# A graph network on one core: half of a table's copy moved from the sort of the edges into the counting ahead of it

### Which function is being tuned?

```python
h = jnp.maximum(_layernorm(x, axis=-1), 0.0)      # x: (50000, 128)
x = x + two_sage_convolutions(h, edge_index, ...)  # means of h[src] over the edges of each dst
h = jnp.maximum(_layernorm(x, axis=-1), 0.0)
x = x + edge_weighted_messages(h, edge_index, edge_attr_50, ...)
h = jnp.maximum(_layernorm(x, axis=-1), 0.0)
x = x + edge_mlp_and_node_mlp(h, edge_index, edge_attr_128, ...)
h = jnp.maximum(_layernorm(x, axis=-1), 0.0)
x = x + attention_over_edges(h, edge_attr_128, edge_index, ...)
return x
```

### Which lines change?

The first 24 parts of x are copied by SyncE during the counting, which before had no work for it; SyncE waits for them before the barrier at the counting's end. The remaining 25 parts are copied in every second step of the sort (`s == 0`).

```diff
+        COPIED_EARLY = NG // 2
+
+        def copy_rows_of_x(sp, g, copied):
+            n = NODES // NG
+            sp.dma_start(x_table[bass.ds(g * n, n), 0:D], ins["x"][bass.ds(g * n, n), :]).then_inc(copied, 16)
+
         def count_destinations():
...
+                    @block.sync
+                    def _(sp):
+                        def copy_x(g, k, s, first):
+                            copy_rows_of_x(sp, g, copied)
+                        ring_loop(sp, COPIED_EARLY, 2, [(0, copy_x)])
+                        sp.wait_ge(copied, 16 * COPIED_EARLY)
...
                         def copy_x(g, k, s, first):
-                            n = NODES // NG
-                            sp.dma_start(x_table[bass.ds(g * n, n), 0:D], ins["x"][bass.ds(g * n, n), :]
-                                         ).then_inc(copied, 16)
+                            if s == 0:
+                                copy_rows_of_x(sp, k + COPIED_EARLY, copied)
                         ring_loop(sp, NG, 2, [(0, load_keys), (1, load_edges), (0, copy_x)])
-                        sp.wait_ge(copied, 16 * NG)
+                        sp.wait_ge(copied, 16 * (NG - COPIED_EARLY))
```

More of the change, by code:

```diff
@@ L364, in count_destinations @@
             taken = sem("count_taken")
+            copied = sem("count_copied")
             with ExitStack() as phase:
```

### What did one profiled run look like?

The page is one execution under the profiler, slowest core; times in us unless marked ns, Lnnn a source line. Parts: engine busy times, 40 slices in busy tenths (PEclk is TensorE's granted clock), DMA queues, the critical chain, the costliest instruction groups (busy, mean ns, idle before and its releaser), DMA issues. The chain is left out here.

```text
span 4016.3 us, 62195 instructions
## 1 busy us (share of the span) xinstructions
PE 2685.5 (67%) x13260; PEld 2062.2 (51%) x13260; DVE 2814.7 (70%) x6864; ACT 1852.5 (46%) x4372; POOL 2535.9 (63%) x2374
## 2 busy tenths in 40 slices
PE   4666305666666777767777774888885998980554
PEld 1333105565566777745555553666663555550443
DVE  7877415655556999967778785888885776766554
ACT  0444215555554666647777773444443555550000
POOL 0455326655546888847777773777775777760677
PEclk9888757777777888878888886998897999995555
DMA  0788995656556999967777774777775555542554
GB/s 19 196 219 216 142 54 164 173 177 175 166 182 232 344 342 344 347 211 239 248 254 238 243 254 152 254 265 258 265 265 166 158 161 165 159 148 33 167 159 131
DMA packets 719683, 811.80 MB, mean 202 GB/s; under 512 B 239080, under 2 KB 434078, under 8 KB 719596
## 3 DMA queue, kind: packets, MB, share of 16 engines
q1 hardware_dynamic: 625292, 660.32, 55.6%
q0 software_dynamic: 69056, 150.30, 12.1%
q10 hardware_dynamic: 25248, 0.20, 0.6%
HBM read 440.93 MB, written 395.29 MB: 208 GB/s over the span
## 5 line engine op out<-in xcount | busy, mean ns | idle before, releaser
L236 POOL DMA_INDIRECT l_hs<-h_table,l_idx x392 | 405.0, 1033 | 278.7 <-PE bank L228 111.0
L236 POOL DMA_INDIRECT c_xs<-x_table,c_idx_a x196 | 184.9, 943 | 280.7 <-issue 114.2
L2557 POOL DMA_INDIRECT out<-l_o,l_row x196 | 216.5, 1105 | 163.5 <-DVE l_o L2600 106.7
L584 POOL DMA_INDIRECT sorted_edges<-sort_edge_in,sort_place_u x196 | 193.8, 989 | 176.1 <-DMA sort_edge_in<-edge_rows 105.7
L1026 PE MATMUL bank<-w_L_gnn_W1l,c_sums 128*128 128x128 f32 x392 | 134.7, 446 | 242.1 <-issue 187.9
L1855 POOL DMA_INDIRECT out<-l_ot,l_out_idx x196 | 223.0, 1138 | 67.5 <-issue 57.3
L236 POOL DMA_INDIRECT c_ys<-y_table,c_idx x196 | 202.3, 1032 | 98.7 <-issue 49.1
L2157 POOL DMA_INDIRECT by_source<-sc_line,sc_place_u x196 | 213.6, 1090 | 69.9 <-issue 67.5
L1026 PEld LDWEIGHTS bank<-w_L_gnn_W1l,c_sums 128*128 128x128 f32 x392 | 109.7, 328 | 252.6 <-issue 252.2
L236 POOL DMA_INDIRECT sc_xs<-x_table,sc_idx x196 | 188.1, 960 | 77.8 <-issue 60.5
L236 POOL DMA_INDIRECT c_xd<-x_table,c_idx_b x196 | 185.7, 947 | 59.8 <-issue 59.4
(11 more groups left out here) (346 smaller groups left out, 9514.4 us busy)
## 6 DMA issues: line engine op xcount, KB each, us to landing
c_xn<-x SPq DMA_DIRECT2D x196, 256.0 KB, 6.4
x_table<-l_x SPq DMA_DIRECT2D x147, 256.0 KB, 4.3
x_table<-x SPq DMA_DIRECT2D x49, 512.0 KB
y_table<-c_yn SPq DMA_DIRECT2D x98, 256.0 KB, 5.0
c_yn<-y_table SPq DMA_DIRECT2D x98, 256.0 KB, 5.9
h_table<-c_hn SPq DMA_DIRECT2D x98, 256.0 KB, 6.9
x_bare<-c_xhn SPq DMA_DIRECT2D x98, 256.0 KB
l_xn<-x_bare SPq DMA_DIRECT2D x98, 256.0 KB, 2.8
```

Of the source, the lines that this page charges most:

```text
L236: pool.indirect_dma_start(into[:, s, j, :], None, table_ap, bass.IndirectOffsetOnAxis(ap=idx[:, s, j:j + 1], axis=0)).then_inc(done, 16)
L584: pool.indirect_dma_start(sorted_edges, bass.IndirectOffsetOnAxis(ap=place_u[:, s, a:a + 1], axis=0), edge_in[:, s, a, :], None).then_inc( ...
L2557: pool.indirect_dma_start(out, bass.IndirectOffsetOnAxis(ap=row[:, s, j:j + 1], axis=0), o[:, s % 2, j, :], None).then_inc(written[s % 2], 16)
```

### What were the times without the change?

| What | us |
|---|---|
| median of the runs | 4019.67 |
| profiled execution, its own time | 4018.0 |
| its span in the trace | 4016.3 |
| counting, last matmul issued at | 96.67 |
| sort, first load issued at | 98.72 |
| sort, last copy of x issued at | 454.37 |
| store of the nodes' columns issued at | 460.70 |
| VectorE busy, whole span | 2814.7 |
| GpSimd busy, whole span | 2535.9 |

### What was expected?

The prediction took VectorE's work without its wait, 6.2 us a step, to bound the gain to 46 us. About two thirds of that, 30 us, with the early copies costing little, gave 3990 us, range 3968 to 4013.

### Faster or slower?

Faster: a run takes 0.75% less time than it did.

The changed kernel takes 3992.41 us, the median of 6 runs (3989.68 to 3997.06), beside 4023.2 us for the kernel before in its 6 runs (4013.53 to 4031.82). The ratio is 0.9925, with a 95% interval of 0.991 to 0.9941: about 31 us less, beside a forecast of 30.

The account below looks back on a forecast made before the run.

Parts of the forecast that it names:

- The early copies are free: In the counting: 24 copies, 50 us or 72 us at 3 us each, fit into SyncE's 77.1 us of standing idle.
- VectorE's own work bounds the step: In the sort: without its wait for keys VectorE needs 6.2 us a step, which bounds the gain to 46 us.
- About two thirds of the bound, 30 us: In the sort: steps with a copy may still wait, so about two thirds of 46 us is gained, 30 us.
- Both waits end with a transfer, so the step is set by transfers: In the sort: VectorE's 33.0 us for keys and GpSimd's 78.4 us for edges mean not arithmetic alone sets the step.
- The way to the other side: Early copies of 3.6 us delay the sort by 9 us; its buffer loop keeps 14.1 us, gaining nothing: 4029 us.

### Why was the prediction right?

**The cause.** The sort had two buffers for the edges. A buffer had to be scattered, its scatter had to land, and it had to be loaded anew before the next scatter from it. In the kernel before one such cycle took 14.1 us for two steps, about the sort's 7.1 us a step, and it had no slack: SyncE waited for a scatter to land ahead of 47 of the 49 loads, and GpSimd waited 43 times, 105.7 us in all, for edges that were still on their way. The waits of the kernel before over the whole sort (total us, times, longest):

```profile
POOL sorted_edges L584 <- DMA sort_edge_in<-edge_rows: 105.7, 43, 5.0
...
ACT sort_place_u L647 <- DMA sorted_edges<-sort_edge_in,sort_place_u: 52.3, 25, 6.1
...
DVE sort_key_cols L502 <- DMA sort_key_row<-dst_rows: 41.8, 33, 2.9
```

The 512 KB copy of every step stood among these transfers. What the copies changed is one link of the cycle, the time from the end of a group's last scatter to the reload of its buffer (in us; medians over groups 8 to 45, worked out from the traces):

| kernel | copies in the sort | the four scatters | to the reload | reload to next scatter | a step, whole sort |
|---|---|---|---|---|---|
| before | 49 | 4.8 | 5.2 | 4.6 | 7.09 |
| changed | 25 | 5.0 | 3.25 | 4.6 | 6.40 |
| all copies in the counting | 0 | 5.5 | 1.5 | 5.7 | 6.29 |
| four buffers, all copies in the sort | 49 | 4.9 | 6.0 | 13.3 | 6.11 |

With the shorter link the sort fell from 340.5 to 307.2 us between first and last place. That the cycle was the cause, and not the bytes as such, shows in the last row: a kernel that kept all 49 copies in the sort and got four buffers instead of two, for the edges, their places and the keys, took 3957.5 us, 1.5% below the kernel before. The reload comes no sooner after the scatter there than before, but the reloaded edges lie ready long before they are scattered. With four buffers for the keys alone, whose loops turn half as often as well, it was 4025.2 us, no faster than before. Four buffers for the edges without those for the keys were not tried.

The Trainium skill, "DMA: Bandwidth & Descriptors", section "Queues, rings and completion order", says that a DMA's increment of its semaphore is a write that lands only after every earlier write of the same DMA engine, across its queues. The trace agrees with that, 5.2 us to the reload with a copy in every step and 3.25 us with one in every second, but it can't tell it from plain sharing of the engines.

**The early copies are free: right.** I had put them at 50 to 72 us, inside 77.1 us for which SyncE stood idle. The 24 parts took about 62 us, 2.6 us each, and the counting ended as before: its last step begins at 96.67 us in both traces. With all 49 copies put back into the sort besides the early ones the kernel took 4028.2 us, ratio 1.0006: no cost and no gain by themselves that the runs could tell. The room ends there: with all 49 parts in the counting the sort started 46.8 us later and the kernel took 4027.9 us, nothing better than before.

**VectorE's own work bounds the step: right within 0.1 us.** I had read 6.2 us a step and a bound of 46 us on the gain out of its wait for keys. Without a copy in the sort VectorE waited for no transfer and GpSimd for 3.4 us, a step took 6.29 us, and the sort lost 38.8 us, 7 less than the bound.

**"About two thirds of the bound, 30 us": right in the sum, in part by luck.** I took two thirds because the steps that keep a copy might still wait. In the changed kernel they hardly did: VectorE's wait for keys fell from 41.8 to 5.1 us over the sort, and the sort lost 33.3 us of the 38.8 that no copy at all would have given, which is 86% and not two thirds. The bound was too high and the share too low, and the two errors met near the measured 31 us. The share was too low because a step without a copy lets the cycle catch up. In the changed kernel GpSimd's steps alternate: from the first scatter of one group to that of the next there are 7.6 us where the reload was issued right behind a copy, and 5.5 us where it was not (means over groups 8 to 45), and GpSimd waited for edges in all 19 groups of the first kind and in 1 of 19 of the second. VectorE, which needs 6.1 to 6.3 us a step, hardly noticed. Half a copy in every step, nearly the same bytes, made GpSimd wait in 35 of these 38 groups, left 19.7 us of VectorE's wait and saved 21.2 us of the sort (4006.7 us in all). That kernel also has twice as many transfers, so a fixed price of each may have a part in it.

**"Both waits end with a transfer, so the step is set by transfers": right, but VectorE's wait for keys was a symptom.** SyncE issues in order: the next keys were asked for only after SyncE had waited for a scatter to land and had issued edges and copy, and in the 33 steps in which VectorE waited for them it could start 6.1 us after their issue (median); in the changed kernel between 140 and 390 us keys landed 3.8 us after their issue (median). In six kernels, from all 49 copies in the sort to none, the sort's length less this wait was 298 to 302 us, so I took it for the cause. With the keys loaded one step earlier the wait fell to 2.0 us and the sort stayed at 338.7 us, because ScalarE then waited 159.8 us, 52.3 before, for scatters to land and passed it on to TensorE and VectorE.

**The way to the other side did not come.** It needed 3.6 us for an early copy, which took 2.6, and a cycle that stays at 14.1 us beside a remaining copy. A cycle with a copy in it measured 12.7 us in the changed kernel.

### What carries over to other kernels?

When every step of a loop waits a little for a transfer, follow one buffer through its cycle (used, landed, loaded, used again). In a steady loop the cycle lasts as many steps as there are buffers, whatever sets the pace, so its length proves nothing; look for slack in it. If every link starts as soon as the one ahead of it ends, the latency of the cycle sets the step, and less traffic among its transfers or more buffers shorten the step. If a loaded buffer lies waiting for its use, as with four buffers here (13.3 us from reload to scatter instead of 4.6), something else sets it. Here four buffers gave 65 us, some 20 of them by side effects (loops that turn half as often, and a store behind the sort that leaves earlier), where moving half of the copy traffic into an idle stage gave 31. A wait that accounts for the time in several variants can still be the end of another wait; take it away alone before believing it.

### What did the runs show of the hardware?

The DMA engines looked almost busy in the kernel before, with a mean share of 0.79 and 208 GB/s between 97 and 400 us, and yet had room: with four buffers the same stretch ran at a share of 0.92 and 249 GB/s. Here a mean share of 0.8 was no proof of a bandwidth limit. The rows, first before, then with four buffers, give the busy time of TensorE, its weight loads, VectorE, ScalarE and GpSimd in the stretch, then the granted clock, the DMA share and GB/s:

```profile
97.00:400.00 303.00, 198.21 (x664) 101.39 (x661) 238.75 (x908) 142.84 (x292) 154.49 (x157) 0.84 0.79 208
```

```profile
97.00:400.00 303.00, 211.64 (x768) 106.21 (x767) 273.33 (x1049) 162.90 (x335) 190.26 (x185) 0.90 0.92 249
```

Copies of 512 KB from DRAM to DRAM in rows of 512 bytes, issued one behind the other with nothing else in flight, took 2.6 us each (24 in about 62 us, some 200 GB/s). Besides, the store of the four columns, 784 KB in pieces of 16 bytes, took 68.9 us from issue to landing before and 68.6 after, longer than all 24 copies in the counting; in the eight traces it took 66.5 to 70.2 us, and SyncE waits for it before the barrier at the sort's end.
